# Embedding copies and the odd accumulator of a recommender tower on ScalarE

## The edit

`take_x0`, the copy of a chunk's 39 embedding columns, moves from VectorE to ScalarE, right behind `relu12`. `relu12` now first copies the odd accumulator to the bank `spare_ps` once the last odd field is summed (`odd_summed`), and `finish_z` reads it from there. At the start ScalarE's order changes: `hidden_hi(0)` and `take_chunk(4)` come earlier, `product_hi(2)` before `pairs_hi(0)`.

```diff
+        def odd_summed(n):
+            if isinstance(n, int) and NCH - 2 <= n < NCH + 2:
+                order = CLOSING if n < NCH else OPENING
+                return F * (n - n % 2) + summed_after(order)[n % 2, F - 2]
+            return F * n + F - 1
...
-            def relu12(n):
+            def relu12(n, u):
+                act.wait_ge(summed, odd_summed(n))
+                wait(act, z_done, n)
+                nc.scalar.activation(spare_ps[:, 0:O], acc[:, u, 1, :], ACT.Copy).then_inc(odd_copied, 1)
                 act.wait_ge(z_done, n + 1)
...
+            def take_x0(n, u, c):
+                wait(act, z_done, n - 1)
+                nc.scalar.activation(x0[:, u, :], x0_all[:, c, 0:F], ACT.Copy).then_inc(x0_ready, 1)
...
             def step1(c):
                 u = c % 2
                 if has(c + 4):
                     take_near(c + 4, u)
                 if c >= 1:
-                    relu12(c - 1)
+                    relu12(c - 1, 1 - u)
+                take_x0(c + 1, 1 - u, c + 1)
                 hidden_hi(c + 1, 1 - u)
                 pairs_hi(c + 1, 1 - u)
...
             def step2(c, u):
-                relu12(NCH + c - 1)
+                relu12(NCH + c - 1, 1 - u)
+                take_x0(NCH + c + 1, 1 - u, c + 1)
                 hidden_hi(NCH + c + 1, 1 - u)
...
             take_near(3, 1)
+            take_x0(0, 0, 0)
+            take_chunk(4)
+            hidden_hi(0, 0)
             take_z0(1)
             relu0(1)
-            hidden_hi(0, 0)
+            product_hi(2, 0)
             pairs_hi(0, 0)
-            take_chunk(4)
-            product_hi(2, 0)
             take_z0(2)
...
-            def take_x0(n, u, c):
-                wait(dve, z_done, n - 1)
-                if isinstance(n, int) and n < NCH:
-                    dve.wait_ge(x0_row, 2 * n + 1)
-                nc.vector.tensor_scalar(x0[:, u, :], x0_all[:, c, 0:F], 1.0, None, ALU.mult).then_inc(x0_ready, 1)
...
             def finish_z(n, u, done):
                 dve.wait_ge(summed, done)
                 wait(dve, z1_relu, n)
-                nc.vector.tensor_tensor(z1_sum[:], acc[:, u, 0, :], acc[:, u, 1, :], ALU.add).then_inc(z_done, 1)
+                dve.wait_ge(odd_copied, n + 1)
+                nc.vector.tensor_tensor(z1_sum[:], spare_ps[:, 0:O], acc[:, u, 0, :], ALU.add).then_inc(z_done, 1)
```

More of the change, by code:

```diff
@@ L235, in dlrm_tower @@
         summed = sem("summed")
+        odd_copied = sem("odd_copied")
         z_done = sem("z_done")
@@ L758, in _ @@
                 step1(c)
-            relu12(NCH - 3)
+            relu12(NCH - 3, 1)
+            take_x0(NCH - 1, 1, NCH - 1)
             pairs_hi(NCH - 1, 1)
@@ L766, in _ @@
             hidden_hi(NCH, 0)
-            relu12(NCH - 2)
+            relu12(NCH - 2, 0)
+            take_x0(NCH, 0, 0)
             round_weights(1, NOG + 7, NOG + 10)
@@ L771, in _ @@
             round_weights(1, NOG + 10, NOG + 15)
-            relu12(NCH - 1)
+            relu12(NCH - 1, 1)
+            take_x0(NCH + 1, 1, 1)
             hidden_hi(NCH + 1, 1)
@@ L776, in _ @@
             round_weights(1, NOG + 15, NSEQ)
-            relu12(NCH)
+            relu12(NCH, 0)
+            take_x0(NCH + 2, 0, 2)
             hidden_hi(NCH + 2, 0)
@@ L781, in _ @@
             step2(NCH - 2, 0)
-            relu12(2 * NCH - 2)
-            relu12(2 * NCH - 1)
+            relu12(2 * NCH - 2, 0)
+            relu12(2 * NCH - 1, 1)
             act.wait_ge(top_in, 16 * 7)
@@ L888, in between, with step2 @@
                         turn0(c + 3, 1 - u)
-                    if q == 12:
-                        take_x0(c + 1, 1 - u, c + 1)
                 for pos in range(NU):
                     scale_unit(1, c, u, ALONE, pos, between)
-            def step2(c, u, final=False):
+            def step2(c, u):
                 n = NCH + c
-                def between(q):
-                    if q == 12 and not final:
-                        take_x0(n + 1, 1 - u, c + 1)
                 for pos in range(NU):
-                    scale_unit(2, n, u, ALONE, pos, between)
+                    scale_unit(2, n, u, ALONE, pos, lambda q: None)
             def split_due(g):
@@ L933, in _ @@
             rest0(dve, nc.vector, 1)
-            take_x0(0, 0, 0)
             z0_add(1)
@@ L948, in between_closing @@
                     turn1(NCH - 3, 1)
-                if q == 6:
-                    take_x0(NCH - 1, 1, NCH - 1)
                 if q == 26:
                     turn1(NCH - 2, 0)
-                    take_x0(NCH, 0, 0)
             def between_opening(q):
@@ L957, in between_opening @@
                     turn1(NCH - 1, 1)
-                    take_x0(NCH + 1, 1, 1)
-                if q == 27:
-                    take_x0(NCH + 2, 0, 2)
             pair_step(1, CLOSING, NCH - 2, 0, between_closing)
@@ L965, in _ @@
             step2(NCH - 2, 0)
-            step2(NCH - 1, 1, final=True)
+            step2(NCH - 1, 1)
         @block.tensor
```

## What the kernel has to compute

```python
x0 = h = e                                     # (512, 39, 16)
for W, b in ((W0, b0), (W1, b1), (W2, b2)):     # 200 outputs each
    z = jnp.einsum('bfd,bgd,ofg->bod', x0, h, W) + b[None, :, None]
    h = jax.nn.relu(z)
    xs.append(h)
z = jnp.sum(jnp.concatenate(xs, axis=1), axis=2)
h = jnp.concatenate([z, dense_ctx], axis=1)
h = jnp.maximum(h @ W_top1 + b_top1, 0.0)
h = jnp.maximum(h @ W_top2 + b_top2, 0.0)
y = h @ W_top3
```

## The kernel as it stood

| | before |
|---|---|
| time, median of 3 (lowest to highest) | 2576.32 us (2576.06 to 2579.57) |
| the profiled execution: its time, its span | 2575.68 us, 2573.9 us |
| PE busy | 2398.4 us, 93% |
| DVE busy | 2017.5 us, 78% |
| ACT busy | 538.5 us, 21% |
| POOL busy | 1416.7 us, 55% |
| waits of PE for the scaled sums (acc), whole span | 82.7 us, 62 times, longest 7.9 |
| of these from 1300 us on | 15.1 us, 7 times, longest 7.9 |
| granted TensorE clock, mean | 0.995 |

### Profiler output for the unedited kernel

How to read it: one execution, slowest core, us unless ns; L and a number is a source line. 1 busy time by engine, 2 the same in 40 slices (tenths; PEclk the granted TensorE clock), 3 DMA queues, 4 the chain that set the end, 5 groups by cost and what they waited for, 6 DMA issues and landing times.

```text
span 2573.9 us, 45887 instructions
## 1 busy us (share of the span) xinstructions
PE 2398.4 (93%) x11792; PEld 2078.6 (81%) x11792; DVE 2017.5 (78%) x5521; ACT 538.5 (21%) x1188; POOL 1416.7 (55%) x1015
## 2 busy tenths in 40 slices
PE   0699999999999999999999799999999999999999
PEld 0588888888888888888888688888888888888885
DVE  4388888888788888888788888878877888888784
ACT  4222222222222222222222311111111111111111
POOL 6377766777657777556665544344434444344430
PEclk9999999999999999999999899999999999999999
DMA  6343333333333333333334521222122212221210
GB/s 175 70 88 72 72 72 78 72 73 72 77 77 73 72 72 72 77 72 72 73 79 104 150 50 40 46 49 49 40 46 49 49 41 45 49 49 42 44 37 0
DMA packets 422061, 169.76 MB, mean 66 GB/s; under 512 B 145922, under 2 KB 421392, under 8 KB 422009
## 3 DMA queue, kind: packets, MB, share of 16 engines
q1 hardware_dynamic: 417017, 167.96, 29.1%
q0 software_dynamic: 4992, 1.29, 0.6%
HBM read 149.95 MB, written 19.17 MB: 66 GB/s over the span
## 4 chain that ended last, share of the span: by engine, by line
PE 85%; issue 7%; DVE 4%; POOL 3%; DMA 1%; DVEq 0%; ACT 0%; SPq 0%; ACTq 0%; POOLq 0%
PE y_ps L1009 17%; PE y_ps L1012 16%; PE y_ps L1010 16%; PE y_ps L1011 16%; PE zo_ps L996 10%; PE zo_ps L997 5%; PE z_ps L985 4%; DVE acc L860 3%; POOL area L529 2%; PE z_ps L986 2%; POOL po_lo L324 0%; DVE w_st L311 0%; POOL area L320 0%; PE xa_ps L973 0%; DVE x L838 0%
## 5 line engine op out<-in xcount | busy, mean ns | idle before, releaser
L860 DVE SCALAR_TENSOR_TENSOR acc<-y_ps,x,acc 128x200 f32<-128x200 f32 x4736 | 1647.8, 416 | 427.3 <-PE y_ps L1012 404.2
L1009 PE MATMUL y_ps<-w_hi,hT 128*128 128x500 f32 (+1 forms) x2048 | 806.5, 394 | 88.2 <-DVE acc L860 82.7
L1010 PE MATMUL y_ps<-w_hi,hT 128*128 128x500 f32 (+1 forms) x2048 | 787.3, 384 | 0.0
L1012 PE MATMUL y_ps<-w_st,hT 126*128 126x500 f32 (+1 forms) x2048 | 786.7, 384 | 0.0
L1011 PE MATMUL y_ps<-w_lo,hT 128*128 128x500 f32 (+1 forms) x2048 | 785.9, 384 | 0.0
L1009 PEld LDWEIGHTS y_ps<-w_hi,hT 128*128 128x128 f32 x2048 | 389.7, 190 | 171.7 <-DVE acc L860 102.3
L535 POOL TENSOR_TENSOR hT<-h_raw,hT 128x128 fp32r<-128x128 f32 x128 | 59.3, 464 | 827.0 <-ACT hT L696 827.0
L1011 PEld LDWEIGHTS y_ps<-w_lo,hT 128*128 128x128 f32 x2048 | 385.7, 188 | 70.9
L1012 PEld LDWEIGHTS y_ps<-w_st,hT 126*128 126x128 f32 x2048 | 386.1, 189 | 69.7
L1010 PEld LDWEIGHTS y_ps<-w_hi,hT 128*128 128x128 f32 x2048 | 390.3, 191 | 58.1
L324 POOL TENSOR_TENSOR po_lo<-area,po_hi 117x1280 fp32r<-117x1280 f32 x127 | 379.8, 2990 | 27.3 <-ACT po_hi L704 26.7
(11 more groups left out here) (89 smaller groups left out, 1396.7 us busy)
## 6 DMA issues: line engine op xcount, KB each, us to landing
area<-z_turned SPq DMA_DIRECT2D x384, 195.0 KB
area<-x_turned SPq DMA_DIRECT2D x64, 409.5 KB
z_turned<-z_turn SPq DMA_DIRECT2D x512, 28.0 KB, 1.6
h_raw<-z_turned SPq DMA_DIRECT2D x128, 64.0 KB
h_raw<-z_turned SPq DMA_DIRECT2D x384, 21.0 KB
area<-w_dram SPq DMA_DIRECT2D x38, 200.0 KB
near_out<-x_turned SPq DMA_DIRECT2D x128, 58.5 KB
area<-w_dram SPq DMA_DIRECT2D x114, 65.6 KB
```

Of the source, the lines that this page charges most:

```text
L860: nc.vector.scalar_tensor_tensor(out=to, in0=part, scalar=scale, in1=to if f >= 2 else zo_sb[:, u, f * O:(f + 1) * O], op0=ALU.mult, op1=A ...
L1009: nc.tensor.matmul(y, hT[:, u, 0, :], w_hi[:, cols], start=True, stop=False)
L1010: nc.tensor.matmul(y, hT[:, u, 1, :], w_hi[:, cols], start=False, stop=False)
L1012: nc.tensor.matmul(y, hT[0:RS, u, 2, :], w_st[0:RS, cols], start=False, stop=True).then_inc(y_done, 1)
```

## Measured

Faster: a run takes 3.2% less time than it did.

The changed kernel takes 2496.12 us (median of 4 runs, 2492.02 to 2498.48) against 2576.61 us for the kernel before (also 4 runs): a ratio of 0.9684, with a 95% interval of 0.9667 to 0.9700. The forecast was 2490, in a range of 2473 to 2515.

A forecast was written before the change was run, and what follows sets the result against it. TensorE was taken to bound the kernel, held up once a step by VectorE in the first hidden layer. Gains of 77, 5 and 4 us, 86 in all, led to 2490 us, 8 times in 10 between 2473 and 2515.

The forecast's parts named there:

- That the copy stands still while GpSimd works: First hidden layer: VectorE's 39-column embedding copy, 2.38 us long, stands still during GpSimd's multiply; in the second layer 0.17 us.
- The gain of a first-layer step: First hidden layer: each waiting TensorE step gets back 1.18 to 1.52 us, say 1.35; some 57 steps give 77 us.
- The start: Start of the kernel: the reordered start gives 4 us.
- The doubled steps: Two doubled steps between the layers: 5 us back of 15 us of TensorE's waits for the scaled sums.
- The odd copy in the first layer: VectorE's final sum waits for ScalarE's copy, losing 0.3 to 1 us a step, under its 2.76 us idleness; TensorE unaffected.
- The second layer: Second hidden layer: TensorE is already fed, so nothing comes back there.

## Review

### Why the prediction was right, and where it missed

The main cause of the measured 80 us is that VectorE's embedding copy of 39 columns no longer meets GpSimd's product of pairs ahead of sums that TensorE waits for. In the kernel before it took up to 2.9 us there and held TensorE up by 1.45 us a step, 84.1 us over 58 steps. Two kernels show it that leave the copy on VectorE: with one operand in PSUM it took 0.19 us at the same place, and the kernel 2495.3 us against 2573.1; with the old form made one half-unit earlier, before VectorE's idle stretch, the kernel took 2495.2 us against 2576.2.

- **That the copy stands still while GpSimd works: right.** The traces add when it does: where it starts behind the product, as in 57 of the 58 steps, it ends 0.03 to 0.05 us after it; where it starts ahead, it does not wait. In the kernel before, one step of the first layer had the copy ahead of the product, by 0.20 us, and took 18.70 us in place of some 20.8. VectorE, then GpSimd:

```profile
667.27 0.29 DVE L838 TENSOR_SCALAR x<-area 128x39 f32 x1
667.51 2.42 DVE L860 SCALAR_TENSOR_TENSOR acc<-y_ps,x,acc 128x200 f32<-128x200 f32 x7
669.97 0.69 DVE L870 TENSOR_TENSOR z_sum<-acc 128x200 f32<-128x200 f32 x1
```

```profile
667.47 2.96 POOL L320 TENSOR_TENSOR area<-area,near_out 117x1280 f32<-117x1280 f32 x1
```

  The copy, ahead, takes 0.29 us. The final sum of two accumulators in SBUF comes late into the same product, which ends at 670.43, and takes 0.69 us in place of 0.37; the scaled sums, which have one operand in PSUM, run through it. The Trainium skill (SBUF — State Buffer, Who interferes with whom) states this as a rule: "Whoever issues first gets the shared pair for the whole instruction". It counts copies and `tensor_scalar` in their two-port modes and instructions with two SBUF inputs, these beside a GpSimd instruction that reads SBUF, among those that meet GpSimd, and excludes others with at most one SBUF input. For VectorE the traces agree: 0.17 to 0.38 us when ahead, up to 2.9 us when behind, 0.19 us with a single SBUF operand and one in PSUM. That GpSimd waits when it comes second is not seen: its product behind such a copy took 2.94 to 2.96 us, and 2.90 to 2.97 otherwise. That the copy ran in a two-port mode is not itself visible in a trace.

- **The gain of a first-layer step: right in kind, slightly small.** The forecast took 1.35 us in 57 steps, 77 us; measured were 1.45 us in 58 steps, 84.1 us. The wait's own row was 1.18 us, counted from the modelled end of the matmul before. The starts of the matmuls show the rest: at the wait that ends at 709.30 us in the kernel before, two starts lie 1.53 us apart and the next two 0.33; at the same place after the change it is 0.19 and 0.23, so 1.44 us less.

- **The start: 4 us foretold, 7.4 measured.** With the embedding copies on ScalarE and its new order at the start, but without the odd copy, step 1 also came 6.8 us earlier; in the three kernels with the copies left on VectorE and the old order it came 0.8 us earlier to 0.6 us later. The order and the copies at the start were not tried apart.

- **The doubled steps: the step that missed.** The prediction counted on 5 us back there, and wrote that ScalarE is mostly free, from its idleness in the second layer. There they lost 7.8 us. ScalarE's list holds the rounding of new weights, which waited 3.8 and 4.1 us for transfers; the odd accumulator's copy waits behind it, and VectorE for that copy, 2.89 and 5.35 us. With the odd copy alone removed those steps took 117.8 us in place of 125.0, and the kernel 2486.2 us against 2573.1. But 117.8 is no less than the 117.2 us before, so the 5 us were not there to be had either. Of the 15.1 us of waits from 1300 us on, 2.6 lay before 1353 us, ahead of these steps, and the embedding copies within them took only 0.2 to 1.0 us each. The longest wait, 7.9 us, ended when VectorE had itself waited 7.51 us for ScalarE's rounding of weights. From the kernel before:

```profile
1453.12 0.98 DVE L311 TENSOR_TENSOR w_st<-area,w_st 126x400 fp32r<-126x400 f32 x1 [7.51 <-ACT w_st L645]
...
1454.49 0.79 PE L1009 MATMUL y_ps<-w_hi,hT 128*128 128x500 f32 x1 [7.89 <-DVE acc L860]
```

  With the embedding copies on ScalarE and no odd copy, the longest wait there was still 8.0 us.

- **The odd copy in the first layer: right.** A loss of 0.3 to 1 us a step for VectorE was foretold; it waits 0.63 us, and TensorE does not feel it, with steps of 19.31 us with and without the copy.

- **The second layer: right.** 1070.78 us before, 1070.90 after.

The sum of the forecast terms, 77, 5 and 4, was 86 us; the profiled executions show 84.1, -7.8 and 7.4, together 83.7. The steps and the start gave 7.1 and 3.4 us more than forecast and the doubled steps 12.8 less, so that the total came this close is in part luck. The medians lie 80.5 us apart, as the profiled execution after the change (2492.0 us) was the shortest of its four.

### What to carry to other kernels

When a short VectorE instruction that touches only SBUF takes many times its usual length, compare its end with GpSimd's: if they agree, make it meet GpSimd less, by another operand (PSUM), another engine or another moment, and see whether VectorE has idle time just ahead of it. Whether the meeting costs anything is read from what waits behind it: 36 us of copies between 300 and 1240 us, made just ahead of VectorE's idle time, cost nothing, while behind it they cost 1.45 us a step. Before an engine gets a new link of a chain, read its whole list: mean idleness says nothing about the stretch in which its list waits for transfers.

### What the runs showed that was not expected

A tie of 0.05 us decides over 2 us. With the odd accumulator's copy added alone, which touches nothing of the embedding copy, the first layer got 25.4 us shorter, mostly because 12 of 49 embedding copies between 300 and 1300 us came just ahead of GpSimd's product in place of 1 of 48. A small shift elsewhere can so pass for a gain of its own: the kernel took 2557.6 us against 2573.1, although the change, beside the moved copies, only costs time.
